# Local attention: the normalised output written by ScalarE instead of VectorE

### What is the reference?

```python
sim = jnp.einsum('bhwid,bhwjd->bhwij', bq, bk)
sim = jnp.where(mask, -jnp.finfo(sim.dtype).max, sim)
attn = jax.nn.softmax(sim, axis=-1)
out = jnp.einsum('bhwij,bhwjd->bhwid', attn, bv)
...
x = x + o @ wo
```

### Which lines change?

ScalarE takes the products of the normalisation: for each half four operations, one for a head, each with the head's reciprocal column as the scale operand. VectorE keeps the reciprocal, and waits before it that the earlier readers of that half of rinv are through. ScalarE has the first half at the head of its step and the second after the squares of q.

```diff
+        def att_normalise(d, t0, e):
+            act.wait_ge(g.rinv_ready, d.times(2, 2 * t0 + e + 1))
+            wait(act, g.OT_ready, d.times(1, t0))
+            v = bank[6][:, 0:C4 * (HD + 1)].rearrange("p (c n) -> p c n", c=C4)
+            for i in range(C4):
+                last = nc.scalar.activation(by_parity(O)[:, e, i, :], v[:, i, 0:HD], ACT.Copy, scale=rinv[:, e, i:i + 1])
+            last.then_inc(g.O_ready, 1)
...
                 on = lambda t: t.within(0, B)
+                if on(d):
+                    att_normalise(d, t0, 0)
                 if on(c):
                     weights_high(c, t0)
                 if on(a):
                     att_squares(a, t0, 0)
+                if on(d):
+                    att_normalise(d, t0, 1)
                 if on(b):
                     att_v(b, t0)
...
         def att_normalise(d, t0, e):
             dve.wait_ge(g.PV_ready, d.times(2, 2 * t0 + e + 1))
+            wait(dve, g.O_ready, d.times(2, 2 * t0 + e - 1))
             v = bank[6][:, 0:C4 * (HD + 1)].rearrange("p (c n) -> p c n", c=C4)
             nc.vector.reciprocal(rinv[:, e, :], v[:, :, HD:HD + 1].squeeze(2)).then_inc(g.rinv_ready, 1)
-            dve.wait_ge(g.rinv_ready, d.times(2, 2 * t0 + e + 1))
-            wait(dve, g.OT_ready, d.times(1, t0))
-            nc.vector.tensor_tensor(by_parity(O)[:, e, :, :], v[:, :, 0:HD],
-                                    broadcast(rinv[:, e, :].unsqueeze(2), [P, C4, HD]), ALU.mult).then_inc(g.O_ready, 1)
```

### What does the profiler show before the change?

One profiled execution on the slowest core, in us unless ns is written; L12 is line 12 of the kernel. 1 busy time (PEld: TensorE's weight loads), 2 busy tenths in 40 slices (PEclk: granted clock), 3 DMA queues, 4 the chain that ended last, 5 costly groups with the idle time before them and its releaser, 6 DMA issues.

```text
span 795.5 us, 18195 instructions
## 1 busy us (share of the span) xinstructions
PE 712.4 (90%) x6544; PEld 588.9 (74%) x6576; DVE 565.9 (71%) x1154; ACT 380.0 (48%) x640; POOL 411.9 (52%) x428
## 2 busy tenths in 40 slices
PE   3899999888889889987899999889989986799998
PEld 3688887666777777766688887777777775688887
DVE  3456667656898898995645746898898897476553
ACT  2333444325566556555344533756656654454332
POOL 1423443228888788871034434978878884022030
PEclk9999999998999999997999999999999998899999
DMA  9200000120000000000200020000000000000000
GB/s 293 81 16 16 15 13 0 28 87 0 6 5 6 7 4 6 7 7 5 97 17 0 0 112 1 2 9 3 7 7 3 6 8 6 6 16 14 26 26 27
DMA packets 12590, 19.84 MB, mean 25 GB/s; under 512 B 928, under 2 KB 11648, under 8 KB 11904
## 3 DMA queue, kind: packets, MB, share of 16 engines
q1 hardware_dynamic: 12544, 19.21, 7.2%
HBM read 15.03 MB, written 2.10 MB: 22 GB/s over the span
## 4 chain that ended last, share of the span: by engine, by line
PE 58%; DVE 18%; issue 12%; ACT 7%; POOL 2%; DMA 1%; SPq 1%; DVEq 1%; ACTq 0%; POOLq 0%
PE bank_set L446 5%; PE bank L446 5%; PE bank_set L671 5%; PE bank_set L448 5%; PE bank_set L447 5%; PE bank L448 5%; PE bank L447 5%; DVE nm L1248 5%; PE bank L471 3%; ACT p L840 2%; DVE qk_a L1220 2%; PE bank_set L676 2%; DVE qk_b L1223 2%; PE bank_set L517 2%; PE bank L647 2%
## 5 line engine op out<-in xcount | busy, mean ns | idle before, releaser
L1506 POOL TENSOR_TENSOR rnorm<-ss,neg_half 128x8 f32<-128x8 f32 x64 | 118.0, 1843 | 63.4 <-DVE ss L1239 63.4
L446 PE MATMUL bank<-att_hi,hT_hi 128*128 128x512 f32 x188 | 86.1, 458 | 4.9 <-DVE hT_lo L1061 4.9
L1513 POOL TENSOR_TENSOR qk<-qk_a,qk_b 128x512 f32<-128x512 f32 x60 | 77.1, 1285 | 18.0 <-DVE qk_b L1223 18.0
L911 ACT ACTIVATE squares<-bank 128x512 f32<-128x512 f32 x62 | 37.0, 597 | 97.4 <-PE bank L448 97.4
L448 PE MATMUL bank<-att_hi,hT_lo 128*128 128x512 f32 x188 | 74.9, 399 | 0.0
L447 PE MATMUL bank<-att_lo,hT_hi 128*128 128x512 f32 x188 | 74.8, 398 | 0.0
L1519 POOL TENSOR_TENSOR qk<-qk,rnorm 128x512 f32<-128x512 f32 x64 | 67.6, 1057 | 5.7 <-DVE qk L1229 0.9
L845 ACT ACTIVATE x_E<-bank_set 128x1024 f32<-128x1024 f32 x32 | 31.0, 1021 | 79.9 <-PE bank_set L522 79.9
L1061 DVE TENSOR_TENSOR p<-E,p 128x512 f16<-128x512 f32 x64 | 63.5, 995 | 6.9 <-ACT p L840 5.7
L1115 DVE TENSOR_REDUCE x_nm<-bank_set 128x8 bf16<-128x1024 f32 x32 | 37.7, 1219 | 42.6 <-PE bank_set L506 42.6
L1233 DVE TENSOR_REDUCE sums<-squares 128x8 f32<-128x512 f32 x64 | 43.6, 681 | 28.3 <-ACT squares L911 28.3
(11 more groups left out here) (169 smaller groups left out, 2297.2 us busy)
## 6 DMA issues: line engine op xcount, KB each, us to landing
stage<-in_wffn SPq DMA_DIRECT2D x2, 2176.0 KB, 8.6
stage<-in_watt SPq DMA_DIRECT2D x2, 2048.0 KB, 10.3
ctx_sb<-in_ctx SPq DMA_DIRECT2D x8, 256.0 KB, 2.7
out<-y_all SPq DMA_DIRECT2D x8, 256.0 KB, 2.1
y_shift<-y_all SPq DMA_DIRECT2D x32, 63.5 KB
x_all<-in_x SPq DMA_DIRECT2D x1, 1792.0 KB, 10.5
wx_sb<-in_wx SPq DMA_DIRECT2D x1, 1024.0 KB, 6.8
select_sb<-in_select SPq DMA_DIRECT2D x1, 384.0 KB, 5.8
```

The source lines that it names most:

```text
L446: nc.tensor.matmul(out_ap, l_hi, r_hi, start=first, stop=False)
L1506: nc.gpsimd.tensor_tensor(rnorm[:, n, :], ss[:, n, :], neg_half[:, 0:H], ALU.pow).then_inc(g.rnorm_ready, 1)
L1513: nc.gpsimd.tensor_tensor(qk[a.slot][:, n, :], qk_a[:, n, :], qk_b[:, n, :], ALU.add).then_inc(g.qk_sum, 1)
```

### How long did it take before?

| | |
|---|---|
| time, median of 3 runs | 799.24 us (798.58 to 799.98) |
| the profiled execution, its own time | 797.35 us |
| its span | 795.5 us |
| PE, busy | 712.4 us (90%) |
| DVE, busy | 565.9 us (71%) |
| ACT, busy | 380.0 us (48%) |
| POOL, busy | 411.9 us (52%) |
| chain that ended last, shares | PE 58%, DVE 18%, issue 12%, ACT 7%, POOL 2% |
| DVE product into O (L1261) | 64 of 424 ns, 27.2 us |
| DVE reciprocal (L1258) | 64 of 170 ns, 10.9 us |
| ACT idle before the exponential (L931) | 63.6 us over 32 |
| start of the scores (L671), two steps running | 250.08 us and 261.99 us |

### What did the forecast say?

The prediction took the attention step to close through VectorE's first reciprocal, product and row maximum, with TensorE nearly full. About 30 steps at 0.1 to 0.15 us give 3 to 4.5 us, so 795.5 us, range 788.5 to 803.

### What happened to the run time?

Run time went down by 0.66%.

| | before | after |
|---|---|---|
| time, median | 799.61 us (798.58 to 800.81) | 793.94 us (792.51 to 796.73) |
| ratio after/before | | 0.9934, 95% interval 0.9908 to 0.996 |
| profiled execution, its own time | 797.35 us | 796.73 us |
| its span | 795.5 us | 794.9 us |
| DVE busy | 565.9 us | 541.9 us |

The account below looks back on a forecast made before the run.

Parts of the forecast that it names:

- the scores would stop waiting for the maximum and wait for ScalarE and the second weighted sum: Local-attention step: scores follow the second weighted sum, itself waiting for ScalarE's first half; 0.1 us shorter, up to 0.35 us.
- The sum of this path: First reciprocal to scores: ScalarE's first half ready near 261.22, second weighted sum ending near 261.9, scores at once.
- ScalarE's idle time ahead of the exponential would just hold the second half: ScalarE: second half puts about 1 us ahead of value copy and exponential, where a wait of about 1.7 us holds it.
- the second half's product, being behind the maximum, gives nothing: VectorE: removing the second 0.42 us product gives nothing, as its time lies before a wait for ScalarE.
- the way to slower: ScalarE's small operations don't overlap, 1.36 us a half; scores 0.2 us later each step, about 806 us; slower has chance 0.22.

### Why was the prediction right, and where a step of it was not?

The main cause: a step of attention closes over VectorE's first reciprocal, and from the end of that to the scores of the next tile it now takes 1.65 and 1.56 us (in the two steps of the loop body) instead of 1.84 and 1.73. Over all 30 steps this stretch adds up to 48.3 us and not 53.1, so it gives 4.8 of the 5.67 us between the medians (799.61 and 793.94 us; by the interval of the ratio the gain is 3.2 to 7.4 us). The rest of the steps adds up to 300.5 us before and after. With one unused ScalarE operation of 0.21 us added ahead of the four, the stretch was 1.86 and 1.76 us again and the kernel took 801.66 us: the gain was gone. With the products of the first half (four of the eight heads) alone on ScalarE the stretch was as short as with both.

- That the scores would stop waiting for the maximum and wait for ScalarE and the second weighted sum: right. TensorE's wait for the maximum fell from 17.8 to 0.3 us, and 31.4 us is now spent waiting for the products on ScalarE. The maximum ends 0.5 us ahead of the scores, at 262.98 against 263.52.
- The sum of this path: 0.1 us to start, four operations in 0.97 us (0.34 us for one, the next every 0.21 us), 0.15 us to start the second weighted sum and 0.53 us for it, 1.75 us in all where the old path took 1.84. Measured in the same step: 0.13, 0.93 (0.314 us for one, the next every 0.205 us), 0.14 and 0.45 us, 1.65 us in all. The weighted sum was the term most off. So 0.19 and 0.17 us were saved in the two steps of the loop body and not 0.1 to 0.15, and 4.8 us in 30 steps where 3 to 4.5 us were forecast. The Trainium skill ("ScalarE: Activation LUTs", section "What ACT_TABLE_LOAD costs") gives 186 ns + 0.833 ns an element, 93 ns for each pointer operand, and an overlap of 93 ns between operations in a row. An estimate from these figures of the page is 332 ns for one of these and 1.05 us for four; the trace has them shorter, 314 ns and 0.93 us.
- That ScalarE's idle time ahead of the exponential would just hold the second half: right. The exponential starts 1.75 us after the scores before and after, though ScalarE's copy of the values ahead of it starts 1.13 us after them and no longer 0.50 us ahead. Nothing is left of the idle time there: the copy ends at 253.64 us, and the exponential starts at 253.64.
- That the second half's product, being behind the maximum, gives nothing: this step failed. With the second half alone on ScalarE the kernel took 794.45 us, 4.9 us less than the kernel before beside it (799.36 us), and in the 30 steps 4.6 us less. The product stood ahead of VectorE's sums of squares, and GpSimd's row of work (power, masks, sum, scaling of qk) begins with those. The last of that row, the scaling, holds up VectorE's subtraction E minus p1 (the low part of the exponentials): it took 1.45 and 1.53 us before, and 0.69 and 0.91 us where VectorE comes ahead of the scaling. So the product did lie on the path, through another engine.
- That error hardly shows in the result, and this was luck: with both halves moved the lead is lost again. The sums stand behind the second reciprocal, which waits for the second weighted sum. That sum now ends directly ahead of the scores, so the second reciprocal starts 0.11 and 0.20 us after them and not 0.23 us ahead. The squares on ScalarE, behind the four operations of the first half, end at about the same time (252.09 us, sums from 252.13). So the sums start 0.24 and 0.30 us after the scores (0.32 before), and GpSimd comes into the same window as before. With the first half alone on ScalarE the kernel took 790.62 us, and with an unused reduction of 0.42 us in place of the second product, 790.40 us. In both GpSimd's scaling starts behind the subtraction and the stretch from the scores to the reciprocal is 0.1 us shorter than with the plain change. Moving the second half as well gave away 2.45 us in the 30 steps (348.22 against 345.77 us).
- The price of the way to slower was worked out too low: four operations without overlap, 1.36 us, come 0.39 us behind the 0.97 us, so the scores would come 0.3 us later than before the change and not 0.2, 9 us in 30 steps and not 6. It did not happen: the four took 0.93 us.

VectorE's smaller load as such (24 us less busy) is not the cause: the kernel with the added reduction is busier on VectorE than the plain change, 288.6 us against 287.7 in the 30 steps, and faster.

### What carries over to other kernels?

Before an operation is called off the path, follow what stands behind it on its engine into the other engines as well: here an operation behind the critical one set when GpSimd started, and GpSimd set when VectorE could subtract. Where two engines block each other, the order in which they arrive can be worth more than the length of the work, so a small delay may be tried as well as a saving: here 0.42 us of unused work in each step brought the kernel from 793.94 to 790.40 us. An added dummy operation for an experiment should read from the same kinds of memory as the one that it stands for; here a product with both inputs in SBUF took 1.19 us in place of 0.42.

### What did the runs show of the hardware?

In these traces an operation of VectorE with both inputs in SBUF and a sum, a scaling or a mask of GpSimd (512 columns each) don't run side by side: whichever starts first keeps its length, and the other is held up. E minus p1 takes 0.69 us when nothing of GpSimd's runs at its start and 1.20 to 1.55 us when it starts in the first 0.4 us of the scaling, ending each time about 0.55 us after the scaling (0.91 us where it starts in the last part of the sum ahead of the scaling, in every second step of the two fastest kernels). When the scaling starts second by 0.15 to 0.20 us it takes 1.40 to 1.45 us and not 1.04. The low part of the feed-forward weights (both inputs in SBUF) takes 0.43 us alone and 0.79 to 0.92 us when it starts in the first 0.1 us of a mask; where it comes 0.05 to 0.12 us first, the mask takes 0.81 to 0.89 us and not 0.63. The product with both inputs in SBUF took 1.19 us next to GpSimd's sum, and the reduction with one input 0.42 us in the same place.

GpSimd's power is the exception: it lasts 1.65 to 2.10 us on 8 columns, and E minus p1, started 0.8 us into it, took 0.68 us.

The Trainium skill has this in "SBUF — State Buffer", section "Who interferes with whom": an instruction of VectorE with two SBUF inputs contends with one of GpSimd that reads SBUF, one with at most one SBUF input (outside its modes with two ports) doesn't, and "Issue order, not op shape, decides who blocks." The traces agree in all three points for the sum, the scaling and the masks. For the power, which reads SBUF too, they show nothing held up at 0.8 us into it, and there the measurement decides.
